# Probabilities turned by DMA in an eight-core attention and FFN layer, with a reordered first stage and butterflies in twos

## What was changed

Three parts. Attention: the transposes on TensorE and ScalarE's copy behind them are gone; SyncE issues one transposing DMA for each item from the probabilities in SBUF to another buffer in SBUF, both of these are four deep, and the product with V comes four slots after the scores. The loads of x for the output sums (`load_acc`) and the stores of the down weights' sums go between the transposing transfers in SyncE's queue, and the buffers of the sums move. First stage: loads in another order, the first transforms placed in the middle of projections and after them in other units, with ScalarE's and VectorE's work moved to match. Ahead of down: the last z tiles are handled in half tiles, and the half butterflies are ordered quad by quad, two independent pairs at a time.

```diff
+        ebuf = [tmp[:, k * 640:(k + 1) * 640] for k in range(4)]
+        atbuf = [xtra[:, k * 640:(k + 1) * 640] for k in range(3)] + [mx[:, 3200:3840]]
...
+        FT = [{}, {}]
+        for th, counts in ((0, {4: (0, 2), 5: (0, 2), 6: (0, 2), 7: (2, 2), 8: (2, 2), 9: (0, 2)}),
+                           (1, {19: (2, 2), 20: (2, 2), 21: (2, 2), 22: (2, 2)})):
...
+        def in_twos(quads):
+            todo = []
+            for k in quads:
+                j = JORDER[k]
+                todo += [(p, k) for p in ([(j, 16 + j)] if k < 8 else []) + late[k] + ([] if k < 8 else [(j, 16 + j)])]
+                todo += [(p, k) for p in [(32 + j, 48 + j), (j, 32 + j), (16 + j, 48 + j)]]
+            alone = quads[0] == 0
+            while todo:
+                p, k = todo.pop(0)
+                two, touched = [p], set(p)
+                for i, (other, q) in enumerate(todo):
+                    if alone or q > k + 2:
+                        break
+                    if not touched & set(other):
+                        two.append(todo.pop(i)[0])
+                        break
+                    touched |= set(other)
...
 # SyncE, first stage
             load_x(1)
+            load_x(2)
+            load_x(3)
+            for dst, src in ((vecs_s, vecs_d), (identf_s, identf_d), (ones_s, ones_d), (h128_s, h128_d)):
+                sy.dma_start(out=dst, in_=src).then_inc(d_const, 16)
             sy.dma_start(out=xtra.bitcast(F32), in_=loraA_d).then_inc(d_loraA, 16)
-            load_x(2)
...
-            load_x(3)
+            sy.wait_ge(d_w[0], 16)
+            load_x(4)
             load_ropes(0)
...
 # SyncE, attention
+            def turn_probs(I):
+                sy.wait_ge(v_nrm, I + 1)
+                if I >= 4:
+                    sy.wait_ge(t_av, I - 3)
+                sy.dma_start_transpose(out=atbuf[I % 4].rearrange("p (k q) -> p k q", q=128),
+                                       in_=ebuf[I % 4]).then_inc(d_tr[I % 4], 16)
+
+            acc_after = {88: 0, 90: 1, 92: 2, 94: 3, 96: 4, 98: 5, 99: 6, 101: 7}
+            for I in range(128):
+                turn_probs(I)
+                if I - 5 in T_SLOT:
+                    store_sums(T_SLOT.index(I - 5))
+                if I in acc_after:
+                    load_acc(acc_after[I])
...
 # TensorE
-            def turn_probs(I):
-                t.wait_ge(v_nrm, I + 1)
...
-                for k in range(5):
-                    mm = t.transpose(ptv[I % 2].bitcast(BF16)[:, k * 128:(k + 1) * 128],
-                                     ebuf[I % 2][:, k * 128:(k + 1) * 128], identb_s)
-                mm.then_inc(t_tr, 1)
...
             def mix(I):
-                t.wait_ge(a_at, I + 1)
+                t.wait_ge(d_tr[I % 4], 16 * (I // 4 + 1))
...
-                if S >= 1:
-                    turn_probs(S - 1)
-                if S >= 2:
-                    mix(S - 2)
+                if S >= 4:
+                    mix(S - 4)
             out_rank(0)
-            turn_probs(127)
-            mix(126)
-            for k in range(4):
-                out_last(k)
-            mix(127)
-            for k in range(4, 16):
+            for k in range(16):
+                if k % 4 == 0:
+                    mix(124 + k // 4)
                 out_last(k)
...
             def g_close(n):
+                if n == NG - 1:
...
+                    product(t_g, bg["E"], n, "p4", raw_w("g", n, 3), xt4, False)
+                    product(t_g, bg["A"], n, "p3", s_g[:, 3072:4096], b22, False)
+                    return
...
 # VectorE
                 if k == 0:
-                    v.wait_ge(a_x1, 16 * (th + 1))
+                    v.wait_ge(a_x1, 16 * th + 8)
+                if k == 2:
+                    v.wait_ge(a_x1, 16 * th + 16)
...
 # ScalarE
             def exponent(I):
-                if I >= 2:
-                    s.wait_ge(t_tr, I - 1)
+                if I >= 4:
+                    s.wait_ge(d_tr[I % 4], 16 * (I // 4))
...
-            def turned(I):
...
-                s.copy(atbuf[I % 2], ptv[I % 2].bitcast(BF16)[:, 0:640]).then_inc(a_at, 1)
```

More of the change, by code:

```diff
@@ L471, in v_of @@
             return sum(not is_rope(X) for X in range(U))
+        FT = [{}, {}]
+        for th, counts in ((0, {4: (0, 2), 5: (0, 2), 6: (0, 2), 7: (2, 2), 8: (2, 2), 9: (0, 2)}),
+                           (1, {19: (2, 2), 20: (2, 2), 21: (2, 2), 22: (2, 2)})):
+            f = 0
+            for u, two in counts.items():
+                for part in range(2):
+                    FT[part][u] = [(th, f + k) for k in range(two[part])]
+                    f += two[part]
         def rope_dst(U):
@@ L545, in build_nc @@
         BT0 = steps.n
[L546 to L553, removed]
+        def in_twos(quads):
[15 more added lines that the diff above has]
+                    touched |= set(other)
+                alone = False
+                yield two, plan_pairs(two), [q for q in quads if all(q != x for y, x in todo)]
+        READY = [0] * 16
+        HALF = [[], []]
+        for phase in range(2):
+            quads = list(range(8 * phase, 8 * phase + 8))
+            over = set()
+            for tiles, plan, done in in_twos(quads):
+                new = [k for k in done if k not in over]
+                over |= set(new)
+                for k in new:
+                    READY[k] = steps.n
+                HALF[phase].append((tiles, plan, new))
         BTH = steps.n - BT0
@@ L738, in prog_gpsimd @@
             gp.memset(lb[64:128, :], 0.0).then_inc(g_zero, 1)
-            gp.dma_start(out=lb[0:64, :], in_=loraB_d).then_inc(d_lora, 16)
             gp.wait_ge(g_zero, 1)
             gp.memset(loraA_s, 0.0).then_inc(g_zero, 1)
+            gp.wait_ge(d_x["a2"], 16)
+            load(LOADS[0])
             gp.wait_ge(d_loraA, 16)
@@ L773, in prog_gpsimd @@
                     j += 1
+                    if j == NT0:
+                        gp.wait_ge(d_ts[2], 16 * NT0)
+                        gp.memset(loraA_s, 0.0).then_inc(g_zero, 1)
+                        gp.wait_ge(g_zero, 3)
+                        gp.dma_start(out=loraA_s.rearrange("p (d c) -> p d c", c=128)[:, :, 0:64],
+                                     in_=loraA_d.rearrange("p (d c) -> p d c", c=64)).then_inc(d_loraO, 16)
                 if k == 28:
@@ L845, in low_rank @@
                 bank = aux_bank(a_s1, si + 1)
-                for d in range(NF):
-                    t.wait_ge(v_h, 16 * si + d + 1)
-                    mm = t.matmul(bank, loraA(d), h_at(SEGS[si], d), start=(d == 0), stop=(d == 15))
+                for k, d in enumerate(FORDER[si]):
+                    t.wait_ge(v_h, 16 * si + k + 1)
+                    mm = t.matmul(bank, loraA(d), h_at(SEGS[si], d), start=(k == 0), stop=(k == 15))
                 mm.then_inc(t_s1, 1)
@@ L854, in first_transform, with project @@
                 t.matmul(bank, hs_at(f), raw[:, f * 512:(f + 1) * 512], start=True, stop=True).then_inc(t_x1, 1)
-            def project(U):
+            def project(U, between=None):
                 hg, u = divmod(U, 32)
@@ L870, in project @@
                                  wslot(("v", hg, d // 8))[:, (d % 8) * 512:(d % 8 + 1) * 512], start=(d == 0), stop=False)
+                        if d == 7 and between:
+                            between()
                     t.matmul(bank, s1v[:, i * 128:(i + 1) * 128], lb[:, hg * 512:(hg + 1) * 512],
@@ L934, in prog_tensor, with transforms @@
                     low_rank(2)
-                project(u)
+                def transforms(part):
+                    for th, f in FT[part].get(u, []):
+                        first_transform(th, f)
+                project(u, lambda: transforms(0))
                 if u in turn_after:
                     turn(turn_after[u])
[L938 to L941, removed]
-                    for k in range(4):
-                        first_transform(1, 4 * (u - 19) + k)
+                transforms(1)
             def out_first(k):
@@ L1085, in second_transform, with last_transform @@
                     t.matmul(pj[th], h128_s, zg_at(n, oh, th * 512, 512), start=True, stop=True).then_inc(t_hz, 1)
-            for n in range(NG + 1):
-                if n < NG:
-                    u_open(n)
+            def last_transform(j):
+                n = NG - 1
+                t.wait_ge(v_z, 2 * n + j + 1)
+                t.wait_ge(a_zh, 4 * n + j - 1)
+                t.matmul(pj[j % 2], h128_s, zg_at(n, j % 2, (j // 2) * 512, 512), start=True, stop=True).then_inc(t_hz, 1)
+            for n in range(NG):
+                u_open(n)
                 if n >= 1:
                     g_close(n - 1)
-                if n < NG:
-                    u_middle(n)
-                    g_open(n)
+                u_middle(n)
+                g_open(n)
                 if n >= 1:
                     second_transform(n - 1, 0)
-                if n < NG:
-                    u_close(n)
+                u_close(n)
```

(123 more changed lines are left out.)

149 lines of the change are left out of this document (66 added, 83 removed).

## The computation

```python
xn = layernorm(x)
# attention, with rank-16 additions to every projection
h = rmsnorm(xn) * norm_w
Q, K, V = lora(h, wq), lora(h, wk), lora(h, wv);  Q, K = rope(Q), rope(K)
attn = softmax(Q @ K.T / sqrt(128) + window_mask(512))
attn_out = xn + lora(attn @ V, wo)
# FFN between two Walsh-Hadamard transforms
t = fwht(xn * SU_ug) / 64
up, gate = t @ W_up.T * scale_up, t @ W_gate.T * scale_gate
z = fwht(silu(gate) * up * SU_dp) / 64
return x + attn_out + z @ W_down.T * scale_dp
```

## Where the time went without the edit

| | |
|---|---|
| median of 3 runs | 2038.11 us (2037.3 to 2043.17) |
| the profiled execution's own time | 2039.13 us |
| its span, slowest core | 2037.6 us (all cores 2027.6 to 2037.6) |
| TensorE matmul busy | 1946.4 us, 96% |
| VectorE busy | 1291.2 us, 63% |
| ScalarE busy | 743.6 us, 36% |
| chain that ended last | PE 90%, DVE 3%, DMA 3%, issue 2%, ACT 1% |
| granted TensorE clock, by core | 0.987 to 0.991 |

### Profiler output for the unedited kernel

The page is one execution under the profiler, slowest core; times in us unless marked ns, Lnnn a source line. Parts: engine busy times, 40 slices in busy tenths (PEclk is TensorE's granted clock), DMA queues, the critical chain, the costliest instruction groups (busy, mean ns, idle before and its releaser), DMA issues.

```text
span 2037.6 us, 32201 instructions; the slowest of 8 cores (2027.6 to 2037.6 us)
## 1 busy us (share of the span) xinstructions
PE 1946.4 (96%) x10088; PEld 925.5 (45%) x10088; DVE 1291.2 (63%) x2602; ACT 743.6 (36%) x1340; POOL 154.5 (8%) x250
## 2 busy tenths in 40 slices
PE   4888999999998998999999999999999799999999
PEld 2443455555554553444444444444444344444444
DVE  6583774674765655566668766776686598492127
ACT  3663565665664550333333333333333300000000
POOL 2000000000002100000000000000000000110010
PEclk9899999999999999999999999999999999999999
DMA  9342743642536339997779877987775788747946
GB/s 251 80 110 63 154 85 68 120 94 58 117 76 178 87 68 268 186 179 153 145 145 200 177 148 147 212 169 148 147 149 119 184 190 154 222 158 151 243 150 222
DMA packets 76117, 304.43 MB, mean 149 GB/s; under 512 B 7920, under 2 KB 13424, under 8 KB 57520
## 3 DMA queue, kind: packets, MB, share of 16 engines
q0 software_dynamic: 35568, 193.21, 50.3%
q1 hardware_dynamic: 40384, 109.15, 16.0%
HBM read 399.07 MB, written 62.91 MB: 227 GB/s over the span
## 4 chain that ended last, share of the span: by engine, by line
PE 90%; DVE 3%; DMA 3%; issue 2%; ACT 1%; DVEq 0%; SPq 0%; ACTq 0%; POOLq 0%
PE sc L1011 30%; PE pj L877 12%; PE sc L1140 9%; PE tv L1011 8%; PE pj L869 8%; PE pj L1140 4%; PE tv L1140 4%; PE pj L957 4%; PE tv L904 2%; PE tv L914 2%; PE sc L892 1%; PE pj L1085 1%; DMA ao<-xs 1%; DMA war<-wsum 1%; PE pj L980 1%
## 5 line engine op out<-in xcount | busy, mean ns | idle before, releaser
L877 PE MATMUL pj<-hreg,war 128*128 128x512 bf16 x1280 | 291.3, 381 | 6.9 <-ACT tmp L1677 6.9
L877 PEld LDWEIGHTS pj<-hreg,war 128*128 128x128 bf16 x1280 | 122.6, 98 | 151.7 <-issue 10.6
L869 PE MATMUL pj<-war,hreg 128*128 128x512 bf16 x768 | 175.7, 382 | 0.6 <-ACT tmp L1677 0.5
L1011 PE MATMUL sc<-yq,war 128*128 128x512 bf16 x768 | 176.2, 379 | 0.0
L1708 ACT COPY tmp<-tv 128x640 bf16<-128x640 bf16 x128 | 88.7, 693 | 158.4 <-PE tv L904 153.3
L1291 DVE CUSTOM_DVE_ANT_0 sc<-sc,mx 128x640 f32<-128x640 f32 x128 | 106.2, 830 | 56.2 <-PE sc L894 52.8
L1011 PE MATMUL sc<-yq,mx 128*128 128x512 bf16 x512 | 120.9, 379 | 0.0
L1701 ACT ACTIVATE tmp<-sc,smax_s 128x640 bf16<-128x640 f32 x128 | 101.9, 796 | 46.8 <-DVE smax_s L1291 45.3
L1011 PEld LDWEIGHTS sc<-yq,war 128*128 128x128 bf16 x768 | 75.2, 98 | 90.6
L869 PEld LDWEIGHTS pj<-war,hreg 128*128 128x128 bf16 x768 | 73.9, 99 | 88.9 <-issue 4.9
L1792 ACT COPY ao<-sc 128x512 f32<-128x512 f32 x96 | 56.4, 587 | 154.3 <-PE sc L1011 154.3
(11 more groups left out here) (354 smaller groups left out, 3621.9 us busy)
## 6 DMA issues: line engine op xcount, KB each, us to landing
war<-wupT POOLq DMA_DIRECT2D x32, 1024.0 KB, 9.6
war<-wgT POOLq DMA_DIRECT2D x32, 1024.0 KB, 10.4
war<-wsum POOLq DMA_DIRECT2D x32, 1024.0 KB, 6.4
war<-wdB POOLq DMA_DIRECT2D x24, 1024.0 KB, 8.7
xtra<-wdT POOLq DMA_DIRECT2D x34, 512.0 KB, 7.4
wsum<-xtra SPq DMA_DIRECT2D x34, 512.0 KB, 2.9
hreg<-xs SPq DMA_DIRECT2D x9, 1024.0 KB, 8.0
war<-wqT POOLq DMA_DIRECT2D x8, 1024.0 KB, 8.8
```

The source lines that it names most:

```text
L869: t.matmul(bank, h_at(seg, d, (i % 4) * 128, 128), wslot(("v", hg, d // 8))[:, (d % 8) * 512:(d % 8 + 1) * 512], start=(d == 0), stop=False)
L877: t.matmul(bank, wslot(w)[:, d * 256 + (i % 2) * 128: d * 256 + (i % 2) * 128 + 128], h_at(seg, d), start=(d == 0), stop=False)
L1011: mm = t.matmul(bank, left[:, d * 128:(d + 1) * 128], right[:, d * 512:(d + 1) * 512], start=(first and d == 0), stop=(d == 7), skip_group ...
```

## Forecast, written ahead of the run

The prediction took TensorE to set the pace of the attention loop and summed 36 + 8 + 3 + 9 - 4 = 52 us saved, so 1986 us. A few waits on transfers during weight loads made it 1989 us, range 1968 to 2045.

## On the chip

Run time stayed within half a per cent, up by 0.39%.

The changed kernel is slower by 0.4%: the ratio to the kernel before is 1.0039, with a 95% interval of 1.0024 to 1.0055, which is about 2046 us against 2038.4. In some executions of both kernels the cores of one die ran at a lower clock and took longer; the ratio leaves these out, which is why the plain median of the changed kernel (2052.7 us) is not the number to use. The profiled execution took 2046.46 us, its slowest core 2044.9 us.

A forecast was written before the change was run, and what follows sets the result against it.

The forecast's parts named there:

- the 36 us that were forecast for TensorE's transposes: Attention loop: taking five transposes, 0.28 us per slot, out of all 128 slots saves 36 us.
- TensorE paces the attention slots, and five transposes less are worth 0.28 us in each of 128: Attention loop: TensorE, busy all 200 us from 300 to 500, sets the pace; removing the transposes saves 36 us.
- The transfer fits: Attention loop: 164 KB per slot of about 4.2 us should fit if turning transfers run near the others' rate.
- its waits were charged with 3 us in all: Weight loads: a few waits on transfers raise the forecast from 1986 to 1989 us.
- The strongest way to the other side: Attention: turning transfers queue behind weight loads; at 5.2 us each, slots grow 0.7 us, kernel about 2112; chance of slower 0.21.
- First stage, 11 us less: First stage: transforms between halves of a projection give back about 8 us, x tiles ahead of the constants another 3.
- Down starts 9 us sooner: End of up and gate: doing the first quad of butterflies at once starts the down product about 9 us sooner.
- The later reload of x1 costs 4 us: End of attention: x1's reload waits for the later last V product; room shrinks to about 15 us, 4 us charged.
- the 1986 us that the forecast's terms add up to: Whole kernel: 36 + 8 + 3 + 9 - 4 = 52 us saved, so 1986, before waits during weight loads.

## Looking back

### Why the prediction missed

The forecast was 1989 us, 49 us faster; the kernel became about 8 us slower. The main cause is the turning transfer, the transposing DMA that takes the place of TensorE's transposes: it lands late beside loads of weights. Without it (the probabilities go untransposed into the product with V, from eight buffers; the rest of the change is in place) the kernel took 2004.5 us (ratio 0.9831 to the kernel before), some 42 us less than the changed kernel. By stages, over the eight cores, the transfer costs 425.6 - 404.7 = 20.9 us in the 96 attention slots with projections and 128.2 - 113.9 = 14.3 us in the 32 with output products after them: 35 us, against the 36 us that were forecast for TensorE's transposes.

- **TensorE paces the attention slots, and five transposes less are worth 0.28 us in each of 128.** Right for the 96 slots: one takes 4.22 us instead of 4.50, and without the transfers all 96 take just 96 times that. In the 32 slots with output products only 2.8 of the 9 us came (116.7 to 113.9) even without the transfers; TensorE waited some 10 us there for the sums of x.
- **The transfer fits, because the DMA engines are busy 0.39 of the loop and 39 GB/s more is little; its waits were charged with 3 us in all.** This step failed; they cost 35. It priced the transfer by its bytes, on the condition that a turning transfer runs near the rate of the others, for which it said itself that it had no row, and with the mean share of a loop whose loads come in bursts. What counts is when a transfer lands. Four slots give it some 15 us after the normalization; beside a burst of loads the first took 27.0, and it landed 0.3 us after the last of these loads, on all eight cores. A plain copy of the same 164 KB on the same queue landed 15.9 us after its issue at worst on the profile's slowest core, and with it the 96 slots took 405.9 us and the kernel 2017.9. So the form of the transfer is the larger part of its price, beside the loads it meets; whether it is its 672 packets of mostly 256 bytes (144 for the copy), its slower issue (1.2 us against 0.465) or the transposing itself stays open. When two of these loads were held back, the 14.3 us lost in slots 4 and 5 fell to about 4, and about 6 us appeared in slots 9 to 12, where the loads had gone.
- **The strongest way to the other side was a transfer too slow to keep one per slot.** The right place, the wrong mechanism. The pace is kept nearly everywhere (the median landing is 4.8 us); a few bursts of loads, around slots 4, 35, 71 and 123, stop TensorE. The clock adds to such stops: 0.50 was granted (the lower of its two levels, 1.2 GHz) from 230 to 235 us, after TensorE had stood still, and the sixteen matmuls behind that wait of 12.15 us took 5.42 us instead of 3.62; behind the wait of 4.75 us in slot 71 they took 5.30.
- **What else shares SyncE's queue was left out of the sum.** Stores of the down sums and loads of x stand behind the turning transfers there, and GpSimd's scaling of x waits for one of those stores through the moved low-rank matrix. With the first and last block of these sums moved out of the loop and a load of V weights held, slots 98 and 99 lost about 7 us instead of 15. That kernel is level with the one before (ratio 0.9983, 0.9955 to 1.0012). The same stores stop the loop once more near slot 71: one took 17.6 us to land beside two loads, the next load of down weights waited for its buffer, and VectorE, ScalarE and then TensorE waited for that load. It cost 3.9 us on average, nothing without the turning transfers, and 0.2 us with plain copies.
- **First stage, 11 us less.** Near: 8.1 us less.
- **Down starts 9 us sooner.** The gap ahead of it is 6.9 us shorter, but the step left out that VectorE feeds the down product. With this part alone the gap fell from 18.5 to 11.6 us, the down product grew by 3.6 us, as VectorE had no slack (29.79 us busy of 30 between 1640 and 1670) and TensorE was idle 3.4 us there, and the kernel did not move measurably (ratio 0.9987, 0.9970 to 1.0005).
- **The later reload of x1 costs 4 us.** Right: the end of attention grew by 3.9 us, and VectorE waits 3.2 us for that load.

The stages add up to +0.7 us on the mean core. The rest of the loss is in the slowest core: the spans lie 22 us apart instead of 10, and 12 us apart without the turning transfers. The two slowest cores are those that lost the most around slot 71 (6.6 and 8.7 us, the others 0.5 to 6.2). Why some cores meet more late transfers than others was not tried.

Even without the turning transfers the kernel stood 18 us above the 1986 us that the forecast's terms add up to. On the mean core some 6 us of that are in the attention slots (those waits on the sums of x), 5 in the down product, and 2 each in the first stage and in the gap ahead of down.

Two statements bear on this. The Trainium skill, "Advanced Engine Details and Errata", X-Bar Transpose (TRN2), says that "TRN2 transpose DMAs are as fast as regular DMAs". For this transfer, 128 x 640 from SBUF to SBUF beside loads of weights, the measurement says otherwise and decides: median landing 4.8 us against 2.9 for a plain copy, worst 27.0 against 15.9. The Trainium skill, "DMA: Bandwidth & Descriptors", Issuing engines are not separate DMA queues, says that transfers started by different engines run on the same 16 DMA engines and interleave. The traces agree that they share, as SyncE's transfers slow down beside GpSimd's loads; but the sharing is uneven, for the first turning transfer landed only after 27.0 us, behind all of these loads, and the first plain copy after 13.8 us, in their midst.

### What to carry to other kernels

Before work is moved from TensorE to a DMA, look for the worst landing beside the largest burst of loads, not at the mean share of the DMA engines, and give the transfer that many slots of room (more room was not tried here); a plain copy of the same bytes in its place, or no transfer at all, shows in one run what the form costs. An average 0.4 of DMA load hides stretches at 1.0: in the kernel before, the share was 0.39 from 300 to 500 us and 1.03 from 225 to 240, just where the first turning transfers would come. A store or a load that shares the queue, and whatever waits for its buffer, belongs to the price as well. And an earlier start of a stage is worth only what its feeding engine has in slack: here a gap shorter by 6.9 us became nothing measurable.

### What the runs showed of the hardware

- One turning transfer of 164 KB makes 672 packets (86,016 for 128); a plain copy of the same bytes makes 144 (18,432 for 128). The DMA share from 240 to 400 us was 0.49 without, 0.59 with the copy and 0.78 with the turning transfer, so in a slot of 4.22 us the copy uses about 0.4 us and the turning transfer 1.2 us of all sixteen engines (an estimate from these shares).
- The issuing instruction of the turning transfer takes 1.2 us on SyncE's queue, that of the copy 0.465. That of the turning transfer took up to 10.2 us while earlier ones had not landed, that of the copy never more than 0.52. Whatever stands behind it in that queue waits as well.
- The first turning transfer, beside four loads of weights, landed 0.3 us after the last of them on each of the eight cores, 26 to 27 us after its issue; beside the two K loads alone it landed 0.7 us after the second, 17.2 us after its issue. The first plain copy landed between the loads. Later turning transfers did not always outlast the loads beside them.
- Beside two loads of 1 MB and one of 512 KB, even a plain copy of 164 KB took 13.8 to 15.9 us to land, against 2.0 at best.
